# Attention scores: grouping the maxima's products by four, with the accumulator banks split three and four

## The chip, the cores and the metric

The kernel runs on all 8 cores of one Trainium2 chip, one image of the batch on each, with the same program and without any exchange between cores. The metric is the device time in microseconds of the slowest core, taken as the median over several executions.

## The reference

The computation has two layers on an input of shape (8, 56, 56, 128). The first is a spectral mixing layer. The second, which the change touches, is attention over all 3136 positions of an image, with 8 heads of 16 channels:

```python
scores = jnp.einsum('bhqd,bhkd->bhqk', q, k) / jnp.sqrt(jnp.float32(d_k))
scores = scores + _spatial_bias_matrix(spatial_bias, H, W)[None, None]
attn = jax.nn.softmax(scores, axis=-1)
ctx = jnp.einsum('bhqk,bhkd->bhqd', attn, v)
```

The spatial bias depends on the distance between the two positions, |h1 - h2| + |w1 - w2|. An output projection, the residual and a layer norm follow.

## The kernel before, in words

After the first layer (`front`), `layer1` does the attention. The image is cut into 49 blocks of 8 by 8 positions. A pass n handles one strip of seven query blocks (448 queries) for four of the eight heads; there are 14 passes (N), seven strips for each half of the heads. In a pass, 98 units each make one tile of exponentials, 128 keys (two key blocks) by 448 queries of one head, in a bank of the accumulator memory.

A unit's scores are made on TensorE by `halves` (lines 841 to 846): two products of 64 output rows each that run side by side. `bias` (line 871) writes the spatial bias into the bank with an identity as weights, `query_key` (line 881) adds the product of keys and queries. For some units (`by_vector`, line 550: heads 0 to 2 of the tiles with `t % 3 == 1`, where the strips of keys and of queries are at most three apart) `bias` makes no product, `query_key` starts the bank, and VectorE adds the bias in place (`add_bias`, line 1080; its instruction is on line 1086). ScalarE then takes the exponential from the bank into one of 14 buffers (`weights`, line 1036). `weigh` (line 906) multiplies four such tiles, one for each head, by the values, in eight products of 32 output rows, into bank 7.

The softmax needs the row maxima one pass ahead. `max_unit` (line 848) makes the query-key product the other way round, 128 queries by 448 keys, two units side by side on the two halves of the array's rows (for the last query block four small products, through `halves`). VectorE adds the bias and takes the maximum in one instruction (`maximum`, line 1076, with a short read-out instruction behind it), and after 49 pairs `join` gathers them. TensorE turns them into rows (`SIDE_ROWS`, lines 941 to 944), and ScalarE copies these beside the queries (line 1023), so that the query-key product of the next pass subtracts them.

The order is written out by hand as slots s from -54 (AHEAD = 54) on; slot s = 49 n + i is position i of pass n and has two units, 2s and 2s + 1. At each slot TensorE does `scores(s, s + 54)` (line 896): the bias of both units, the query-key product of both, then the maxima's products of pair s + 54. Then, at odd positions i from 3 on (and at 0 and 1 for the pass before), it weighs one tile, and makes a side product where one is due (`side`, line 924): projections of queries, keys and values in the ramp, rows of maxima at i = 46, the output projection at i = 28 of the later passes. For s below 0, the ramp, there are only maxima's products and sides. VectorE's order at each slot is: the bias additions of the slot's two units, the two maxima of pair s + 54, `join` where a pass is complete, an inversion at i = 13, one step of the layer norm where one is under way. ScalarE does the slot's two exponentials, a context copy at i = 2, and the copies of the sides.

The eight banks are split. A ring of four (EB = 0, RING = 4) holds scores and side products, which are used in the order of the list `ring`, so that `emptied` (called at the start of `bias`, line 875, and of `side`) waits for what stood four places earlier. Three (AB = 4, MAXIMA = 3) hold the maxima's products, where `max_unit` waits at line 858 for the maximum three units earlier. One (CB = 7) holds the context.

The twelve units of three tiles are taken in the order of THREE_TILES; the units that VectorE adds the bias to are numbers 2, 5 and 9 of them, counted from 0. Weighing at i = 6k + 3 needs the tile whose last unit is number 4 of group k, at i = 6k + 5 the one whose last is number 9.

Of the kernel before, what the change touches and what calls it, by code (L numbers as in the profile page):

```python
# [448 lines left out]
def layer1(nc, a, w, scr, out):  # L449
# [9 lines left out]
    with ExitStack() as ctx:  # L459
# [4 lines left out]
        NP = 49  # L464
        N = B * NG * NB
        LEAD = 5
        AHEAD = NP + LEAD
# [34 lines left out]
        LAST = N - 1  # L502
        ps = ctx.enter_context(nc.psum_tensor("l1_ps", [128, 8, 512], F32))

        EB, AB, CB = 0, 4, 7
        RING, MAXIMA = 4, 3

        set_up, folded_in = sem("l1_set_up"), sem("folded_in")
        crossed, across_ready, chan_used, h_mixed, blended = sem("crossed"), sem("across_ready"), sem("chan_used"), sem("h_mixed"), sem("blended")
# [40 lines left out]
        def by_vector(unit):  # L550

            n, (t, head) = unit // 98, tile_and_head(unit)
            return t < 21 and t % 3 * 2 == MIDDLE and head < HEADS_BY_VECTOR and n % NB - t // 3 + NB - 1 in MIDDLE_ROWS
# [74 lines left out]
        def weighed_at(s):  # L628

            n, i = divmod(s, NP)  # L630
            if i in (0, 1) and n >= 1:
                return [(n - 1, 23 + i)]
            if 0 <= n < N and i >= 3 and i % 2:
                return [(n, (i - 3) // 2)]
            return []
# [204 lines left out]
        def _(pe):  # L840
            def halves(bank, part, lhs, rhs, start):

                for h in range(2):
                    last = nc.tensor.matmul(ps[h * BT:(h + 1) * BT, bank, 0:CH], lhs(part, h), rhs(part, h),  # L844
                                            start=start, stop=True, skip_group_check=not start)
                return last

            def max_unit(mu):

                mp, e = divmod(mu, 2)  # L850
                n, i = divmod(mp, NP)
                g, kc, r = n // NB % NG, i // 7, i % 7
                if i == 0 and e == 0:
                    pe.wait_ge(queries_in[n % XB], (n // XB + 1) * 32)
                if n % NB == 0 and r == 0 and e == 0 and kc < len(keys_in[g]):
                    pe.wait_ge(keys_in[g][kc], 32)
                if mu >= MAXIMA:
                    pe.wait_ge(max_done, mu - MAXIMA + 1)
                part, bank, keys = slice(e * BT, e * BT + BT), AB + mu % MAXIMA, slice(kc * CH, (kc + 1) * CH)
                if r < 6:  # L860
                    head, first = r % 2 * 2 + e, r // 2 * 2 * BT
                    last = nc.tensor.matmul(ps[:, bank, 0:CH], qs[n % XB][part, head, first:first + 2 * BT], ks[g][part, head, keys],  # L862
                                            start=True, stop=True)
                else:
                    last = halves(bank, part, lambda part, h: qs[n % XB][part, 2 * h + e, (NB - 1) * BT:NB * BT],
                                  lambda part, h: ks[g][part, 2 * h + e, keys], True)
                last.then_inc(score_ready, 1)
# [3 lines left out]
            def bias(unit):  # L871

                n = unit // 98
                kb = key_blocks(tile_and_head(unit)[0])
                emptied(pe, unit)
                if by_vector(unit):
                    return
                halves(bank_of(unit), every_row, lambda part, h: id64[part, :],
                       lambda part, h: w["bias"][part, n % NB - kb[h][0] + NB - 1, NB - 1 - kb[h][1]:2 * NB - 1 - kb[h][1], :], True)

            def query_key(unit):

                n = unit // 98
                g, (t, head) = n // NB % NG, tile_and_head(unit)
                kb = key_blocks(t)
                if unit % 98 == 0:
                    pe.wait_ge(rows_copied, n + 1)
                    if n % NB == 0:
                        pe.wait_ge(beside_set[g], HG)
                heads = [head] * 2 if t < 24 else [head, 2 + head]  # L890
                last = halves(bank_of(unit), every_row,
                              lambda part, h: ks[g][part, heads[h], token0(*kb[h]):token0(*kb[h]) + BT],
                              lambda part, h: qs[n % XB][part, heads[h], :], by_vector(unit))
                last.then_inc(exp_ready, 1)

            def scores(ep, mp):

                for unit in (2 * ep, 2 * ep + 1):
                    bias(unit)
                for unit in (2 * ep, 2 * ep + 1):  # L900
                    query_key(unit)
                if mp < N * NP:
                    for mu in (2 * mp, 2 * mp + 1):
                        max_unit(mu)

            def weigh(n, t):
# [54 lines left out]
            for s in slots:  # L961
                n, i = divmod(s, NP)
                if s < 0:
                    for mu in (2 * (s + AHEAD), 2 * (s + AHEAD) + 1):
                        max_unit(mu)
                elif n < N:
                    scores(s, s + AHEAD)
                for where in weighed_at(s):
                    weigh(*where)
                if s == N * NP + I_SPREAD:  # L970

                    pe.wait_ge(ctx_copied, N)
                    nc.tensor.matmul(ps[:, CB, 0:CH], spread[:], ctx_raw[LAST % 2][:], start=True, stop=True).then_inc(sums_spread, 1)
                for what in sides_at(s):
                    side(*what)
# [85 lines left out]
        def _(dve):  # L1061
            def maximum(unit):

                n, i = divmod(unit // 2, NP)
                e, c, kc, r = unit % 2, n % NB, i // 7, i % 7
                if r < 6:
                    s0 = NB - 1 - r // 2 * 2 - PAIR_FROM
                    bias, tile = w["pair_bias"][:, kc - c + NB - 1, s0:s0 + NB, :], r * 2 + e
                else:
                    bias, tile = w["edge_bias"][:, kc - c + NB - 1, :, :], 12 + e  # L1070
                dve.wait_ge(score_ready, unit + 1)
                if unit >= 2:
                    dve.wait_ge(max_done, unit - 1)
                if i == 0 and n >= 2:
                    dve.wait_ge(neg_ready, (n - 1) * 3)
                nc.vector.tensor_tensor_reduce(summed[unit % 2][:], ps[:, AB + unit % MAXIMA, 0:CH],  # L1076
                                               bias.rearrange("p s t -> p (s t)"), 1.0, LOWEST, ALU.add, ALU.max,
                                               partial[n % 2][:, tile, kc:kc + 1]).then_inc(max_done, 1)
# [9 lines left out]
            def join(n):  # L1088

                dve.wait_ge(max_done, (n + 1) * 2 * NP)  # L1090
                if n:
                    dve.wait_ge(side_ready, side_number[SIDE_ROWS, n - 1] + 1)
                part = partial[n % 2]
                nc.vector.tensor_reduce(neg_max[:, 0:3, 0:HG], part[:, 0:12, :].rearrange("p (u j) k -> p u j k", j=HG),
                                        AX.X, ALU.max, negate=True)
                nc.vector.tensor_reduce(neg_max[0:BT, 3, 0:2], part[0:BT, 12:14, :], AX.X, ALU.max, negate=True).then_inc(neg_ready, 1)
                nc.vector.tensor_reduce(neg_max[BT:128, 3, 2:4], part[BT:128, 12:14, :], AX.X, ALU.max, negate=True).then_inc(neg_ready, 1)
                dve.wait_ge(neg_ready, n * 3 + 2)
                nc.vector.tensor_copy(neg_max[:, :, BT:BT + HG], neg_max[:, :, 0:HG]).then_inc(neg_ready, 1)
# [122 lines left out]
            for s in slots:  # L1222
                n, i = divmod(s, NP)
                mp = s + AHEAD

                for unit in (2 * s, 2 * s + 1):
                    if 0 <= s < N * NP and by_vector(unit):
                        add_bias(unit)
                if mp < N * NP:
                    maximum(2 * mp)  # L1230
                    maximum(2 * mp + 1)
                    if (mp + 1) % NP == 0:
                        join(mp // NP)
                if n >= 1 and i == 13:
                    if n - 1 < LAST:
                        invert(n - 1)
                    else:
                        divide_last()
                if n >= 1 and i == I_MIX and (n - 1) // NB % NG == 1:
                    finish = norm((n - 1) % NB, n - 1)  # L1240
                if finish:
                    next(finish, None)
# [68 lines left out]
```

## Time and profile before

| | |
|---|---|
| median of 3 runs | 1438.37 us (1434.8 to 1483.53) |
| the profiled execution | 1436.81 us |
| its span, slowest core (core 1) | 1435.0 us; the cores 1423.4 to 1435.0 us |
| mean granted clock of TensorE, core 1 | 0.949 |
| TensorE busy | 1357.0 us, 95% |
| VectorE busy | 1046.9 us, 73% |
| ScalarE busy | 765.0 us, 53% |
| GpSimd busy | 103.0 us, 7% |

The span runs from the first to the last instruction of the slowest core; the profiled execution's own time has some 2 us more around it. In the profile PE is TensorE's matmul side, PEld its weight loads, DVE is VectorE, ACT is ScalarE. A line of a timeline gives the start in us, the length in us, the engine, the line of the program, the operation, what it writes and reads, the count where several were merged, and in brackets for how long the engine had been idle and who released it. The lengths of matmuls that follow each other overlap, so intervals are best read from start to start. In rows of the chain in order of time, the first number is the start, the second the length.

### The profile page before, as it was taken

To read this page: it belongs to the slowest core of one execution; us is meant where nothing else is said; L and a number is where in the kernel's file an instruction comes from. 1 tells how busy PE (TensorE), PEld (TensorE's weight loads), DVE (VectorE), ACT (ScalarE), POOL (GpSimd) and SP (SyncE) were. 2 spreads that over 40 slices of the span, in tenths; PEclk is the share of its full clock that TensorE was granted. 3 is DMA by queue.
4 is the path that set the end of the run, shared out by engine and by line. 5 is a ranking of instruction groups with operands and counts; after the bars stand their busy time and mean duration, and the time that the engine had idled before them with its cause. 6 is when DMAs were issued, how large, how long until landed. Compare 5 with 4: busy or idle time off the path is not lost.

```text
span 1435.0 us, 28873 instructions; the slowest of 8 cores (1423.4 to 1435.0 us)
## 1 busy us (share of the span) xinstructions
PE 1357.0 (95%) x10180; PEld 490.4 (34%) x10180; DVE 1046.9 (73%) x3369; ACT 765.0 (53%) x1560; POOL 103.0 (7%) x105
## 2 busy tenths in 40 slices
PE   6797859999999999999999999999999999999995
PEld 3344422323333333333333333333333333333332
DVE  1444686787787878878787788787887888878323
ACT  1222225145666566666666666665656565565663
POOL 0011045200000000000000000000101010010101
PEclk9899865589999999999999999999999999999998
DMA  7825034200000000000000000000000000000000
GB/s 157 157 56 98 23 111 131 48 1 1 9 8 9 8 6 11 1 15 2 8 8 8 9 8 8 2 15 1 15 8 15 8 1 21 1 9 8 15 2 13
DMA packets 33607, 37.08 MB, mean 26 GB/s; under 512 B 8353, under 2 KB 30518, under 8 KB 33334
## 3 DMA queue, kind: packets, MB, share of 16 engines
q1 hardware_dynamic: 32710, 33.50, 10.1%
q10 hardware_dynamic: 752, 1.74, 0.6%
q8 instruction: 80, 1.31, 0.4%
q14 instruction: 65, 0.53, 0.1%
HBM read 26.63 MB, written 8.58 MB: 25 GB/s over the span
## 4 chain that ended last, share of the span: by engine, by line
PE 79%; DVE 4%; issue 3%; ACT 1%; POOL 0%; ACTq 0%; DVEq 0%
PE l_ps L844 40%; PE l_ps L920 21%; PE l_ps L862 14%; PE l_ps L933 1%; DVE summed L1076 1%; DVE l_ps L1086 1%; PE l_ps L936 1%; PE l_ps L949 1%; PE l_ps L953 1%; PE l_ps L950 0%; DVE x_t_sb L1203 0%; DVE partial L1076 0%; ACT ctx_raw L1044 0%; DVE recip L1200 0%; PE l_ps L938 0%
## 5 line engine op out<-in xcount | busy, mean ns | idle before, releaser
L1036 ACT ACTIVATE branch_rows<-l_ps 128x448 f32<-128x448 f32 x1372 | 663.4, 544 | 425.9 <-PE l_ps L844 289.3
L1076 DVE CUSTOM_DVE_ANT_0 summed<-l_ps,pair_bias 128x448 f16<-128x448 f32 x1176 | 676.8, 620 | 147.7 <-PE l_ps L862 146.3
L844 PE MATMUL l_ps<-qs,ks 128*64 128x448 f16 x2744 | 376.2, 353 | 0.0
L844 PE MATMUL l_ps<-bias,id 128*64 128x448 f16 x2300 | 350.9, 368 | 0.4 <-ACT qs L1023 0.4
L920 PE MATMUL l_ps<-branch_rows,v 128*32 128x448 f32 x2800 | 335.6, 551 | 3.3 <-ACT branch_rows L1036 1.6
L862 PE MATMUL l_ps<-ks,qs 64*128 64x448 f16 x1176 | 265.3, 375 | 6.2 <-DVE partial L1076 5.8
L844 PEld LDWEIGHTS l_ps<-bias,id 128*64 128x64 f16 x2300 | 94.2, 107 | 321.6 <-ACT branch_rows L1036 214.5
L1086 DVE TENSOR_TENSOR l_ps<-l_ps,middle_bias 128x448 f32<-128x448 f32 x222 | 139.5, 628 | 65.3 <-PE l_ps L844 65.3
L844 PEld LDWEIGHTS l_ps<-qs,ks 128*64 128x64 f16 x2744 | 156.5, 110 | 86.0 <-issue 0.6
L862 PEld LDWEIGHTS l_ps<-ks,qs 64*128 64x128 f16 x1176 | 75.2, 93 | 250.7 <-issue 128.3
L1076 DVE CUSTOM_DVE_ANT_0 summed<-l_ps,edge_bias 128x448 f16<-128x448 f32 x196 | 114.2, 620 | 22.6 <-PE l_ps L844 22.3
L1076 DVE DVE_READ_ACCUMULATOR2_ANT partial<- 128x1 f32 x1372 | 113.9, 83 | 0.0
L920 PEld LDWEIGHTS l_ps<-branch_rows,v 128*32 128x32 f32 x2800 | 55.0, 108 | 79.3 <-issue 62.8
L209 PE MATMUL front_ps<-samples,dft 112*112 112x448 f32 x128 | 53.5, 583 | 19.9 <-ACT odd L293 10.5
L236 PE MATMUL front_ps<-mlp_t,dft 112*120 112x448 f32 x128 | 54.0, 581 | 8.4 <-DVE samples L388 6.6
L777 POOL TENSOR_TENSOR ctx<-ctx_raw,recip 128x448 f32<-128x448 f32 x7 | 8.0, 1139 | 617.7 <-DMA recip<-inverse_scratch 617.7
L844 PE MATMUL l_ps<-ks,qs 64*64 64x448 f16 x392 | 47.2, 390 | 0.4 <-DVE partial L1076 0.4
L209 PEld LDWEIGHTS front_ps<-samples,dft 112*112 112x112 f32 x128 | 24.4, 192 | 48.6 <-issue 27.7
L789 POOL TENSOR_SCALAR res<-res,moments,newton 128x128 f32<-128x128 f32 x24 | 18.7, 793 | 278.2 <-DVE newton L1180 278.2
L236 PEld LDWEIGHTS front_ps<-mlp_t,dft 112*120 112x120 f32 x128 | 24.7, 197 | 35.4 <-issue 33.7
L1023 ACT CAST qs<-l_ps 4x448 f16<-4x448 f32 x56 | 26.5, 519 | 15.8 <-PE l_ps L944 15.3
L316 ACT COPY samples<-front_ps 56x448 f32<-56x448 f32 x16 | 8.4, 524 | 40.8 <-PE front_ps L236 40.8
(119 smaller groups left out, 532.0 us busy)
## 6 DMA issues: line engine op xcount, KB each, us to landing
stacks_scratch<-ctx SPq DMA_DIRECT2D x28, 224.0 KB, 2.4
near<-planes_scratch SPq DMA_DIRECT2D x64, 78.0 KB
qs<-stacks_scratch SPq DMA_DIRECT2D x28, 112.0 KB, 2.7
recip<-inverse_scratch SPq DMA_DIRECT2D x52, 56.0 KB, 1.9
samples<-in_z_h SPq DMA_DIRECT2D x2, 784.0 KB, 11.9
samples<-in_z_w SPq DMA_DIRECT2D x2, 784.0 KB, 19.3
mlp_t<-in_mlp_h_t SPq DMA_DIRECT2D x1, 1568.0 KB, 24.3
x_t_sb<-in_x_t SPq DMA_DIRECT2D x1, 1568.0 KB, 27.2
```

Of the source, the lines that this page charges most:

```text
L209: last = nc.tensor.matmul(ps[0:KT, 2 * (1 - odd_half) + im, 0:HALF], dft[:, odd_half, k, c0:c0 + KT], samples[:, r, odd_half, k, :], start ...
L236: last = nc.tensor.matmul(ps[0:GP + W, IB + n % 2, 0:HALF], rec[:, k, pair * 2 * GP:pair * 2 * GP + GP + W], mlp_t[:, k, hf * HALF:(hf + 1 ...
L789: last = nc.gpsimd.tensor_scalar(res[:, u, :], res[:, u, :], moments[:, u, 0:1], newton[:, 0, u:u + 1], ALU.subtract, ALU.mult)
L844: last = nc.tensor.matmul(ps[h * BT:(h + 1) * BT, bank, 0:CH], lhs(part, h), rhs(part, h), start=start, stop=True, skip_group_check=not start)
L862: last = nc.tensor.matmul(ps[:, bank, 0:CH], qs[n % XB][part, head, first:first + 2 * BT], ks[g][part, head, keys], start=True, stop=True)
L920: last = nc.tensor.matmul(ps[32 * j:32 * j + 32, CB, 0:CH], v[:, v0:v0 + 32], p[unit % PB][:], start=t == 0, stop=t == KTILES - 1, skip_gr ...
L933: last = nc.tensor.matmul(ps[:, bank, 0:CH], (wq, wk)[what - SIDE_Q][:], strip(0, CH), start=True, stop=True)
L936: nc.tensor.matmul(ps[:, bank, u * C:(u + 1) * C], strip(u), wv[:], start=True, stop=True)
L1023: last = nc.scalar.copy(qs[m % XB][beside, j, :], ps[beside, bank, 0:CH])
L1036: nc.scalar.activation(p[unit % PB][:], ps[:, bank_of(unit), 0:CH], ACT.Exp).then_inc(exp_done, 1)
L1076: nc.vector.tensor_tensor_reduce(summed[unit % 2][:], ps[:, AB + unit % MAXIMA, 0:CH], bias.rearrange("p s t -> p (s t)"), 1.0, LOWEST, AL ...
L1086: nc.vector.tensor_tensor(scores, scores, w["middle_bias"][:, row].rearrange("p s t -> p (s t)"), ALU.add).then_inc(bias_added, 1)
```

## The change

Three things change. The banks are split as three for scores and side products (RING = 3) and four for the maxima's products (AB = 3, MAXIMA = 4). The maxima's products are made at even s only, four units (the pairs s + 54 and s + 55) in one go, and VectorE takes the four maxima at even s too, after that slot's bias additions; `join` stays behind the pair that completes a pass. And each unit's bias and query-key product are made together, where both biases came first before.

```diff
--- before.py
+++ after.py
@@ -502,8 +502,8 @@
         LAST = N - 1
         ps = ctx.enter_context(nc.psum_tensor("l1_ps", [128, 8, 512], F32))
 
-        EB, AB, CB = 0, 4, 7
-        RING, MAXIMA = 4, 3
+        EB, AB, CB = 0, 3, 7
+        RING, MAXIMA = 3, 4
 
         set_up, folded_in = sem("l1_set_up"), sem("folded_in")
         crossed, across_ready, chan_used, h_mixed, blended = sem("crossed"), sem("across_ready"), sem("chan_used"), sem("h_mixed"), sem("blended")
@@ -897,10 +897,9 @@
 
                 for unit in (2 * ep, 2 * ep + 1):
                     bias(unit)
-                for unit in (2 * ep, 2 * ep + 1):
                     query_key(unit)
-                if mp < N * NP:
-                    for mu in (2 * mp, 2 * mp + 1):
+                if mp % 2 == 0 and mp < N * NP:
+                    for mu in range(2 * mp, 2 * mp + 4):
                         max_unit(mu)
 
             def weigh(n, t):
@@ -961,8 +960,9 @@
             for s in slots:
                 n, i = divmod(s, NP)
                 if s < 0:
-                    for mu in (2 * (s + AHEAD), 2 * (s + AHEAD) + 1):
-                        max_unit(mu)
+                    if s % 2 == 0:
+                        for mu in range(2 * (s + AHEAD), 2 * (s + AHEAD) + 4):
+                            max_unit(mu)
                 elif n < N:
                     scores(s, s + AHEAD)
                 for where in weighed_at(s):
@@ -1226,11 +1226,12 @@
                 for unit in (2 * s, 2 * s + 1):
                     if 0 <= s < N * NP and by_vector(unit):
                         add_bias(unit)
-                if mp < N * NP:
-                    maximum(2 * mp)
-                    maximum(2 * mp + 1)
-                    if (mp + 1) % NP == 0:
-                        join(mp // NP)
+                if mp % 2 == 0 and mp < N * NP:
+                    for pair in (mp, mp + 1):
+                        maximum(2 * pair)
+                        maximum(2 * pair + 1)
+                        if (pair + 1) % NP == 0:
+                            join(pair // NP)
                 if n >= 1 and i == 13:
                     if n - 1 < LAST:
                         invert(n - 1)
```

## Rows read from the trace of the kernel before

**Rows 1.** The page, part 1: busy us, share of the span, instructions.

```profile
PE 1357.0 (95%) x10180; PEld 490.4 (34%) x10180; DVE 1046.9 (73%) x3369; ACT 765.0 (53%) x1560; POOL 103.0 (7%) x105
```

**Rows 2.** The page, part 4: the chain that ended last, by line.

```profile
PE l_ps L844 40%; PE l_ps L920 21%; PE l_ps L862 14%; PE l_ps L933 1%; DVE summed L1076 1%; DVE l_ps L1086 1%; PE l_ps L936 1%; PE l_ps L949 1%; PE l_ps L953 1%; PE l_ps L950 0%; DVE x_t_sb L1203 0%; DVE partial L1076 0%; ACT ctx_raw L1044 0%; DVE recip L1200 0%; PE l_ps L938 0%
```

**Rows 3.** Busy time by stage: us, then each engine's busy us, clock, DMA.

```profile
216.00:296.00 80.00, 74.41 (x196) 23.75 (x195) 59.15 (x215) 25.17 (x36) 27.63 (x23) 0.50 0.28 77
296.00:1338.00 1042.00, 1040.15 (x8802) 355.85 (x8803) 853.01 (x2905) 636.82 (x1324) 36.26 (x36) 1.00 0.03 8
```

**Rows 4.** Timeline of a plain period: start us, us, engine, line, operation.

```profile
705.39 0.57 PE L844 MATMUL l_ps<-bias,id 128*64 128x448 f16 x4
...
705.80 0.55 PE L844 MATMUL l_ps<-qs,ks 128*64 128x448 f16 x4
706.19 0.98 ACT L1036 ACTIVATE branch_rows<-l_ps 128x448 f32<-128x448 f32 x2 [1.08 <-PE l_ps L844]
...
706.27 0.36 PE L862 MATMUL l_ps<-ks,qs 64*128 64x448 f16 x2
...
706.57 0.57 PE L844 MATMUL l_ps<-bias,id 128*64 128x448 f16 x4
706.67 0.62 DVE L1076 CUSTOM_DVE_ANT_0 summed<-l_ps,pair_bias 128x448 f16<-128x448 f32 x1 [0.88 <-PE l_ps L862]
...
707.45 0.36 PE L862 MATMUL l_ps<-ks,qs 64*128 64x448 f16 x2
...
707.74 0.96 PE L920 MATMUL l_ps<-branch_rows,v 128*32 128x448 f32 x8
...
708.63 0.57 PE L844 MATMUL l_ps<-bias,id 128*64 128x448 f16 x4
```

**Rows 5.** Timeline late in the last pass, no maxima left.

```profile
1376.67 0.55 PE L844 MATMUL l_ps<-qs,ks 128*64 128x448 f16 x4
1377.05 0.55 PE L844 MATMUL l_ps<-bias,id 128*64 128x448 f16 x4
1377.26 0.63 DVE L1086 TENSOR_TENSOR l_ps<-l_ps,middle_bias 128x448 f32<-128x448 f32 x1 [1.70 <-PE l_ps L844]
1377.43 0.54 PE L844 MATMUL l_ps<-qs,ks 128*64 128x448 f16 x4
1377.92 1.42 ACT L1036 ACTIVATE branch_rows<-l_ps 128x448 f32<-128x448 f32 x3 [0.31 <-DVE l_ps L1086]
1378.52 0.96 PE L920 MATMUL l_ps<-branch_rows,v 128*32 128x448 f32 x8 [0.55 <-ACT branch_rows L1036]
```

**Rows 6.** Timeline of the ramp's first maxima.

```profile
217.11 0.62 DVE L1076 CUSTOM_DVE_ANT_0 summed<-l_ps,pair_bias 128x448 f16<-128x448 f32 x1 [2.50 <-PE l_ps L862]
...
217.66 0.62 DVE L1076 CUSTOM_DVE_ANT_0 summed<-l_ps,pair_bias 128x448 f16<-128x448 f32 x1
217.80 0.55 PE L862 MATMUL l_ps<-ks,qs 64*128 64x448 f16 x1 [0.35 <-DVE partial L1076]
```

**Rows 7.** The page, part 5: the bias additions of VectorE.

```profile
L1086 DVE TENSOR_TENSOR l_ps<-l_ps,middle_bias 128x448 f32<-128x448 f32 x222 | 139.5, 628 | 65.3 <-PE l_ps L844 65.3
```

**Rows 8.** The chain in order of time: weighing blocks one group apart.

```profile
727.19 0.89 PE l_ps L920 x8
...
736.77 0.89 PE l_ps L920 x8
```

**Rows 9.** Timeline of the ramp: a side product, and VectorE after it.

```profile
261.33 1.65 PE L936 MATMUL l_ps<-wv,x_t_sb 128*128 128x128 f32 x6
...
264.11 0.62 DVE L1076 CUSTOM_DVE_ANT_0 summed<-l_ps,pair_bias 128x448 f16<-128x448 f32 x1 [1.69 <-PE l_ps L862]
```

**Rows 10.** Timeline where the rows of maxima are made and copied.

```profile
770.90 0.34 PE L943 MATMUL l_ps<-id,neg_max 128*128 128x128 f16 x3
...
771.53 1.91 ACT L1023 CAST qs<-l_ps 4x448 f16<-4x448 f32 x4
```

## The prediction

> **What bounds the kernel now.** The totals come first: TensorE is busy 95% of the span and VectorE 73% [rows 1], and the chain that ended last lies on TensorE's lines 844, 920 and 862 [rows 2]. By stages, TensorE is busy 1040 of the 1042 us of the scoring stage, at a granted clock of 1.00; the 80 us ramp ahead of it runs at 0.50 with VectorE busy 59 [rows 3]. So in the scoring stage each nanosecond between two product groups counts.
>
> I then read one period of two slots, start to start [rows 4]. Four bias products (two concurrent pairs) take 0.41, four query-key products to the next shape 0.47, a pair of maxima's products 0.30, again the scores, again maxima 0.29, the eight weighing products 0.89: 3.24 us. Where scores follow scores, a pair costs 0.19 (two in 0.38) [rows 5]. So the last pair before another shape costs 0.10 more (0.29), and in the 0.41 of the bias products the second pair after a change costs some 0.02 more (0.21). That period has five shape changes.
>
> Latencies to ScalarE and VectorE, start to start: query-key product to exponential 0.39, two exponentials 0.44 apart (0.98 for both), maxima's product to its maximum 0.40 [rows 4]. Second query-key product (1376.86) to VectorE's bias addition 0.40, from there to the exponential 0.66, from there until the waiting engine starts 0.60 [rows 5]. Maxima follow each other at 0.55 and free their bank after 0.69 [rows 6]. A bias addition takes 0.63, for 222 units [rows 7].
>
> **Where the blocks fall.** Units 2, 5 and 9 of each 12 (six slots, three periods) get their bias from VectorE where the query block is within 3 of the key block: 37 such groups of 49 in each half of the heads, 74 in all (74 x 3 = 222). Such a group takes 9.58 us now [rows 8], against 9.72 for three plain periods. Weighing stands at odd positions i of a pass, the new four maxima at even s = 49n + i. In even passes the order is scores, maxima, scores, weighing; in odd ones scores, maxima, weighing, scores.
>
> **Plain periods.** Four at a time takes out one maxima block (0.29) and puts a second pair into the other. No row shows that pair at full clock: its bounds are 0.19 (same shape) and 0.29 (as dear as a change); I take 0.21, what the second pair after a change costs elsewhere. An even pass has 3.24 - 0.29 + 0.21 = 3.16, gain 0.08. In an odd pass the two score blocks touch as well, which saves 0.10 + 0.02: 3.04; with three banks the fourth unit waits for the first one's exponential, 0.39 + 0.60 = 0.99 against 0.95: 3.08, gain 0.16. Maxima run in 58 plain periods of even and 48 of odd passes: -4.6 and -7.7 us. Bias and query-key interleaved is the same count of same-shape pairs: nothing, and if changing weights in the middle costs the 0.02 of a second pair, at most 0.06 a slot is lost.
>
> Here a rule speaks against the change. The Trainium skill, "TensorE: Matmul & The Clock Gate", Part 3, says that a weight load overlaps running matmuls only when its row group differs; the second pair of maxima uses the row groups of the first, so its load would show, and the sum would be that of the rival at 0.29. Its "TensorEngine Tiling (Array Packing)", Key Properties, says that changing the tiling mode drains the engine, which would leave the second pair at 0.19; the 0.29 against 0.19 in the rows agrees with it.
>
> **Vector groups, even pass.** Times from the first maxima products T0. VectorE starts maxima at 0.40 and is free at 0.40 + 4 x 0.55 = 2.58. Unit 2's query-key product starts at 0.51, but its bias addition is behind all four maxima: 2.58, exponential 3.24, bank free 3.83. With three banks unit 5 needs that bank. TensorE has done unit 3, weighing (1.20 to 2.09) and unit 4, wants unit 5 at 2.49 and gets it at 3.83: a stall of 1.34. The next maxima start at T1 = 4.12. Unit 5's product at 3.83 is ready for VectorE at 4.23 and its addition is now ahead of the maxima, which start at 4.86 and leave VectorE free at 7.04 (last one started 6.50, its bank free 7.19; the second pair of the next four wants it at 7.30). Unit 6 needs unit 3's exponential (4.27, wanted 4.63), unit 8 unit 5's (5.49, wanted 6.40): no wait. T2 = T1 + 0.51 (maxima) + 0.88 (scores of units 6 and 7) + 0.89 (weighing) + 0.69 (scores of 8 and 9) = 7.09. Unit 9's addition at 7.20, exponential 7.86, done 8.45; weighing wants it at 7.09 + 0.51 + 0.88 = 8.48. The next T0 is at 8.48 + 0.89 + 0.88 = 10.25. Against 9.58 that is +0.67; 37 groups: **+24.8**. Before, four banks and only two maxima in front hid this.
>
> **Vector groups, odd pass.** Unit 2's query-key product stands 0.67 ahead of the maxima's products, its addition goes first: -0.27, exponential 0.39, and VectorE is free at 0.36 for maxima that start at 0.40 anyway. Weighing ends at 1.40, unit 5's product is at 1.80, its addition waits for the maxima until 2.58, exponential 3.24. Unit 7 needs unit 4's exponential (2.01, free 2.60; wanted 2.36): 0.24. T1 = 3.08. Unit 8 wants unit 5's bank (3.83) at 4.48. Unit 9's addition waits until 5.66, exponential 6.32; unit 11 waits 0.23 for unit 8; T2 = 6.16; weighing at 6.66 waits for 6.91; unit 3 of the next group waits 0.23. Next T0 at 9.48: -0.10, 33 groups: -3.3.
>
> **The rest.** Ramp: before a side product VectorE can have one more finished product in store with four banks, 0.55 of the 1.69 us for which it idles there [rows 9]; 13 sides: -7.1, if the clock stays at 0.50. Rows of maxima: ScalarE's four copies start 0.63 after the products and take 1.91 [rows 10]. Three banks bring the second unit after next into the bank that they read and the one behind it into the bank of a unit whose exponential is behind the copies. Laid out from the rows' products in an even pass (0.30 for them, 0.88 scores, 0.89 weighing), TensorE wants the first at 2.07 and gets it near 2.56, the other is 0.1 late: 0.6 in 7 passes, +4. In odd passes maxima stand between, which covers it. Last 54 slots, without maxima: four units on three banks, 27 x 0.05 and some 0.2 in 4 groups: +2. Norm steps of the passes from 8 on stand in front of additions in four groups of even passes, 0.3 each: +1. First sides (blends on VectorE set their pace, products follow) and all DMAs: nothing; no queue is moved past another.
>
> **Sum** against the profiled execution, 1436.81 us (span 1435.0, median of the runs 1438.37): -4.6 - 7.7 + 24.8 - 3.3 - 7.1 + 4 + 2 + 1 = +9.1, so 1446 us. A median of undisturbed runs should stand like the profile's own time; I say 1445.
>
> **Rivals.** (a) Forecast, chance 0.60: gains and the 1.34 stall nearly cancel, 1445. Its own range: the second maxima pair at 0.19 takes off 0.02 in some 280 unstalled periods (6 us); each 0.2 in the latency of the stall moves 7: 1430 to 1460.
> (b) The change saves no shape-change time: the second maxima pair costs 0.29. Where nothing waits anyway (58 + 48 plain periods, two of three in 37 even groups, three in 33 odd) that is 279 x 0.08 = +22: **1467**. For it: both pairs use the same rows, and their weights are 128 columns wide. Against: bias to query-key with different weights in the same rows passes at 0.19 [rows 5]. It decides against the kernel above 0.18 for that gap with the stall as laid out. Chance 0.15.
> (c) Slower: VectorE's queue makes odd passes stall as even ones do. Place: unit 5's addition behind maxima. It decides once the addition starts 0.65 later than I lay it out (unit 8 wants the bank 0.65 after it is free), say if maxima are held by late products. Price 1.3 in 33 groups: 1445 + 43 = **1488**. For it: VectorE has 3 x 0.63 + 12 x 0.55 = 8.5 of 9.48 us in such a group. Against: every group starts with VectorE waiting for TensorE. Chance 0.08.
> (d) Faster: the bank wait is hidden, because additions come through early or are paid by idle time elsewhere: 1445 - 37 x 1.34 = **1395**. For it: the odd pass shows how little is missing. Against: VectorE takes its queue in order, and unit 2's addition is written behind the maxima. Chance 0.10.
> (e) More gain than laid out on the plain side (ramp clock back at 1.00 sooner, no waits in odd groups): **1425**. Chance 0.07.
>
> **Numbers.** Most likely 1445. The range 1410 to 1475 takes in (a), (b) and (e) and leaves out (c) and (d) with 0.18. Two per cent (29 us, 1410 and 1467) is about what a measurement can tell from no change. Faster: (d), 0.10. Slower: (c), 0.08, and the upper half of (b), 0.07: 0.15. Within: 0.75.
>
> **What would show it.** Second maxima pair 0.21 after the first (0.29: (b)). In even vector groups a wait of about 1.3 us of a query-key product of unit 5 for ScalarE's exponential, none in plain periods; such groups at 10.25, odd ones at 9.5, plain periods at 3.16 and 3.08. VectorE's bias additions starting 2 us after their products in even passes. Ramp shorter by 7. Wrong if the groups keep 9.6, if waits of 1.3 stand in odd passes, or if TensorE's clock leaves 1.00 in the scoring stage.

## The result, and the profile after

The changed kernel takes 1444.44 us (median of 7 runs; 1438.37 for the kernel before in the same call). The ratio of comparable runs is 1.0043, with a 95% interval of 1.0028 to 1.0059: slower by less than 2%. In some executions of either kernel one die runs at a lower granted clock and takes longer, and these are left out of every ratio. The profiled execution took 1443.27 us, its slowest core 1441.5, against 1436.81 and 1435.0. The forecast was 1445 in 1410 to 1475.

The sum was near, but two of its parts were off in opposite directions: the ramp gave more than forecast and the scoring stage cost more. I cut the span in two at the first bias product. **Ramp**, from the first maxima's product to there: 80.1 us on every core before, 65.1 to 68.6 after. **Scoring stage**, from there to the last weighing block: 1117.8 to 1118.2 before, 1136.1 to 1137.9 after. So the ramp gave 12 to 15 us and the scoring stage cost 18 to 20. The slowest cores can be compared directly, since what runs ahead of the ramp took them almost equally long (216.5 us before, 216.1 after).

The page after, part 1 (busy us, share of the span, instructions) and part 4 (the chain by line), beside [rows 1, 2]:

```profile
PE 1306.5 (91%) x10180; PEld 449.6 (31%) x10180; DVE 1048.8 (73%) x3369; ACT 763.4 (53%) x1560; POOL 102.4 (7%) x105
...
PE l_ps L844 31%; PE l_ps L919 17%; PE l_ps L862 8%; ACT branch_rows L1036 5%; DVE l_ps L1086 3%; DVE summed L1076 3%; DVE partial L1076 2%; PE l_ps L935 1%; PE l_ps L948 1%; ACT qs L1023 1%; PE l_ps L952 1%; PE l_ps L949 0%; DMA stacks_scratch<-ctx 0%; ACT ctx_raw L1044 0%; PE l_ps L937 0%
```

The same instructions are busy 50 us less on TensorE, in a longer span: shape changes went, and waiting came. The chain now passes through ScalarE's exponential (5%) and VectorE's bias addition (3%, from 1%).

Busy time by stage on core 1 (stretch, its length, then busy us of PE, PEld, DVE, ACT, POOL, the granted clock, DMA share, GB/s), beside [rows 3]:

```profile
206.00:286.00 80.00, 71.13 (x244) 24.63 (x244) 66.35 (x238) 30.04 (x45) 27.64 (x23) 0.61 0.31 81
286.00:1338.00 1052.00, 995.44 (x8782) 317.22 (x8780) 851.36 (x2887) 631.84 (x1316) 36.29 (x36) 1.00 0.03 8
```

TensorE was busy 1040 of 1042 us and is now busy 995 of 1052. The clock is 1.00 in the scoring stage as before, but 0.61 in the 80 us that hold the ramp, not 0.50.

Where the waiting is, by the list of waits of core 1 (us in total, times, longest):

```profile
PE l_ps L844 <- ACT branch_rows L1036: 41.7, 37, 1.4
```

A query-key product waits 37 times, once per even vector group. The timeline of one (start us, us, engine, line, operation, idle time and releaser in brackets):

```profile
450.00 0.55 PE L862 MATMUL l_ps<-ks,qs 64*128 64x448 f16 x4
450.39 0.62 DVE L1076 CUSTOM_DVE_ANT_0 summed<-l_ps,pair_bias 128x448 f16<-128x448 f32 x1 [0.63 <-PE l_ps L862]
450.48 0.11 PEld L844 LDWEIGHTS l_ps<-qs,ks 128*64 128x64 f16 x2 [0.37 <-ACT branch_rows L1036]
450.48 0.38 PE L844 MATMUL l_ps<-qs,ks 128*64 128x448 f16 x2
...
450.69 0.36 PE L844 MATMUL l_ps<-bias,id 128*64 128x448 f16 x2
...
451.17 0.96 PE L919 MATMUL l_ps<-branch_rows,v 128*32 128x448 f32 x8
...
452.27 0.36 PE L844 MATMUL l_ps<-qs,ks 128*64 128x448 f16 x2
...
452.58 0.63 DVE L1086 TENSOR_TENSOR l_ps<-l_ps,middle_bias 128x448 f32<-128x448 f32 x1
453.24 1.42 ACT L1036 ACTIVATE branch_rows<-l_ps 128x448 f32<-128x448 f32 x3 [2.53 <-DVE l_ps L1086]
453.84 0.11 PEld L844 LDWEIGHTS l_ps<-qs,ks 128*64 128x64 f16 x2 [1.64 <-ACT branch_rows L1036]
453.84 0.38 PE L844 MATMUL l_ps<-qs,ks 128*64 128x448 f16 x2 [1.21 <-ACT branch_rows L1036]
```

Unit 2's query-key product is at 450.48. Its addition starts at 452.58, 2.10 later, right behind four maxima begun at 450.39 (0.39 after their products); exponential 0.66 after that, and unit 5 gets the bank 0.60 later, at 453.84. It could have followed unit 4's product at 452.27 by 0.19: a stall of 1.38, laid out at 1.34. (The lists give less, 1.21 here, since they count idle time only from the modelled end of the product before.) The same view shows the four maxima's products: 0.48 from 450.00 to the scores, so the second pair adds 0.19 to 0.20 to the pair's 0.29 [rows 4].

In an odd pass (core 1, PE) one row among many waits, and the groups show a thing that I had not laid out:

```profile
531.14 0.55 PE L862 MATMUL l_ps<-ks,qs 64*128 64x448 f16 x4
531.62 0.96 PE L919 MATMUL l_ps<-branch_rows,v 128*32 128x448 f32 x8
...
534.22 0.36 PE L862 MATMUL l_ps<-ks,qs 64*128 64x448 f16 x2
534.52 0.38 PE L844 MATMUL l_ps<-ks,qs 64*64 64x448 f16 x4
534.83 0.96 PE L919 MATMUL l_ps<-branch_rows,v 128*32 128x448 f32 x8
...
537.91 0.96 PE L919 MATMUL l_ps<-branch_rows,v 128*32 128x448 f32 x8
...
541.27 0.96 PE L919 MATMUL l_ps<-branch_rows,v 128*32 128x448 f32 x8 [0.20 <-ACT branch_rows L1036]
```

Four maxima of one shape take 0.48. A four with an **edge pair** takes 0.61, since the edge pair's products have another shape (64*64) and the change is back inside the four. One pair in seven is an edge pair, so two fours in seven hold one. Plain periods are 3.08 (534.83 to 537.91) and 3.20 with an edge pair (531.62 to 534.83); in even passes 3.13 and 3.25.

### The profile page after: what moved, and what is told of

It is laid out like the page before. It is cut to its first block, busy times and chain, and to the rows that moved or that the text cites. A ratio compares the mean times of both kernels' runs of the same rounds, so it can differ in the third digit from the quotient of the medians.

```text
span 1441.5 us, 28800 instructions; the slowest of 8 cores (1430.4 to 1441.5 us)
## 1 busy us (share of the span) xinstructions
PE 1306.5 (91%) x10180; PEld 449.6 (31%) x10180; DVE 1048.8 (73%) x3369; ACT 763.4 (53%) x1560; POOL 102.4 (7%) x105
## 4 chain that ended last, share of the span: by engine, by line
PE 59%; issue 10%; DVE 9%; ACT 6%; DMA 0%; SPq 0%; POOL 0%; ACTq 0%; DVEq 0%; POOLq 0%
PE l_ps L844 31%; PE l_ps L919 17%; PE l_ps L862 8%; ACT branch_rows L1036 5%; DVE l_ps L1086 3%; DVE summed L1076 3%; DVE partial L1076 2%; PE l_ps L935 1%; PE l_ps L948 1%; ACT qs L1023 1%; PE l_ps L952 1%; PE l_ps L949 0%; DMA stacks_scratch<-ctx 0%; ACT ctx_raw L1044 0%; PE l_ps L937 0%
## 5 line engine op out<-in xcount | busy, mean ns | idle before, releaser
L1076 DVE CUSTOM_DVE_ANT_0 summed<-l_ps,pair_bias 128x448 f16<-128x448 f32 x1176 | 666.4, 620 | 138.6 <-PE l_ps L862 137.9
L844 PE MATMUL l_ps<-qs,ks 128*64 128x448 f16 x2744 | 468.2, 354 | 42.4 <-ACT branch_rows L1036 42.4
L844 PE MATMUL l_ps<-bias,id 128*64 128x448 f16 x2300 | 427.7, 367 | 9.2 <-ACT qs L1023 1.9
L844 PEld LDWEIGHTS l_ps<-bias,id 128*64 128x64 f16 x2300 | 128.7, 108 | 403.3 <-ACT branch_rows L1036 323.1
L862 PE MATMUL l_ps<-ks,qs 64*128 64x448 f16 x1176 | 189.7, 366 | 6.4 <-DVE partial L1076 6.1
L862 PEld LDWEIGHTS l_ps<-ks,qs 64*128 64x128 f16 x1176 | 41.5, 94 | 136.4 <-DVE partial L1076 70.5
L844 PE MATMUL l_ps<-ks,qs 64*64 64x448 f16 x392 | 40.2, 385 | 0.8 <-DVE partial L1076 0.8
```

## The experiments

Theory: VectorE's queue in even passes holds unit 2's bank, 1.34 x 37 = 50 us, which eats what the fewer shape changes give. Rivals: the three banks as such, or four products in a row as such, cost the time. All times below are medians, ratios are against the kernel before in the same call (1436 to 1438 us), and every variant computes the whole reference.

**1. The addition moved forward** (`e1_add_after_two`): on the changed kernel, the next slot's additions stand behind two of the four maxima in even passes.

```diff
+                    ahead = (2, 4)[n % 2]
+                    for number, mu in enumerate(range(2 * mp, 2 * mp + 4)):
+                        if number == ahead and s >= 0:
+                            ...  # add_bias of units 2s+2 and 2s+3, once
+                        maximum(mu)
```

> The changed kernel, with one thing moved on VectorE: in even passes the bias additions of the slot after the four maxima are taken after the second of the four, not after the fourth. Theory (the stall is the addition of unit 2 behind four maxima, and the ring of three makes unit 5 wait for it): the addition starts 2 x 0.55 = 1.09 us earlier, the wait of 1.4 us in each of 37 even groups falls to some 0.3, the group from 10.36 to about 9.3 us, the kernel from 1444 to about 1404. Rival (the loss sits in the interleaved order of bias and query-key products, or in the second pair of maxima's products): no change, 1444. Second rival (VectorE itself is the bound, so what is moved forward comes back as late maxima): the wait moves to the maxima's products, 1430 to 1444.

Measured: 1404.56 us, 0.9771 [0.9748, 0.9794]. The same place in its timeline:

```profile
448.50 0.38 PE L844 MATMUL l_ps<-qs,ks 128*64 128x448 f16 x2
...
449.51 0.63 DVE L1086 TENSOR_TENSOR l_ps<-l_ps,middle_bias 128x448 f32<-128x448 f32 x1
...
450.17 1.42 ACT L1036 ACTIVATE branch_rows<-l_ps 128x448 f32<-128x448 f32 x3 [1.44 <-DVE l_ps L1086]
450.29 0.86 PE L844 MATMUL l_ps<-qs,ks 128*64 128x448 f16 x4
...
450.77 0.11 PEld L844 LDWEIGHTS l_ps<-qs,ks 128*64 128x64 f16 x2 [0.55 <-ACT branch_rows L1036]
```

The addition starts 1.01 after its product, not 2.10, and the query-key products of units 4 and 5 stand in one row (450.29, x4): unit 5's is at 450.77, 0.48 after unit 4's where 0.19 was possible, so 0.29 of the stall is left. No product, bank or instruction was added or taken away: 40 us lay in the place of one addition in VectorE's queue. The scoring stage is 1098.3 to 1099.5.

**2. No additions on VectorE** (`e2_no_vector_bias`), on the changed kernel:

```diff
-HEADS_BY_VECTOR = 3
+HEADS_BY_VECTOR = 0
```

> The changed kernel with HEADS_BY_VECTOR = 0: TensorE makes all biases, VectorE adds none. Theory: the chain product, addition, exponential, bank is gone, so every group takes three plain periods: 9.50 in even passes (10.36 with additions) and 9.36 in odd ones (9.36 to 9.53): 37 x 0.86 + 33 x 0.1 = 35 us less, about 1409, in spite of 222 more pairs of bias products (42 us of TensorE work at 0.19). Rival (the ring of three banks costs by itself, whoever adds the bias): waits for ScalarE of over 0.3 us remain and the time stays over 1430, or rises by up to 42 us.

Measured: 1404.97 us, 0.9769 [0.975, 0.9787]; passes of 78.8 (even) and 77.4 (odd), no wait on ScalarE's exponential. TensorE makes 444 more bias products, and it is still 39 us faster: VectorE's help costs more than it gives once it stalls a bank.

**3. The new order alone** (`e3_order_alone`), on the kernel before:

```diff
                 for unit in (2 * ep, 2 * ep + 1):
                     bias(unit)
-                for unit in (2 * ep, 2 * ep + 1):
                     query_key(unit)
```

> The kernel before with only the order of its score products changed: bias, query-key of a unit, then bias, query-key of the next; the banks and the maxima are as before. Theory: same count of same-shape pairs, 0.88 us for a block as now: 1437 to 1440. Rival (each switch between bias weights and query-key weights costs 0.02): 686 slots x 0.02 to 0.04 = 14 to 28 us more, 1452 to 1466.

Measured: 1436.38 us, 0.9985 [0.9973, 0.9997]. With four banks the order is worth next to nothing, as costed.

**4. The fours at odd slots in every pass** (`e4_phase`), so that scores stand in front of the maxima everywhere: `due` is computed per slot, two pairs at odd i, one more at i = 0 of odd passes.

```diff
-                if mp % 2 == 0 and mp < N * NP:
-                    for mu in range(2 * mp, 2 * mp + 4):
-                        max_unit(mu)
+                for pair in maxima_at[ep]:
+                    max_unit(2 * pair)
+                    max_unit(2 * pair + 1)
```

> The changed kernel with the four maxima's products (and the four maxima) at odd positions i of every pass, just ahead of a weighing, not at even s; in odd passes nothing moves but one pair at the pass boundary. Theory: even passes then behave as odd ones: unit 2's addition goes ahead of the maxima, unit 5's is late without anybody waiting, groups of 9.4 in place of 10.36 (37 x 0.96 = 36 us), plain periods 3.08 in place of 3.13, the rows of maxima no longer stall: about 1405. Rival (it is not the place of the four maxima in VectorE's queue but their number): groups in even passes stay at about 10.3, 1440 or more.

Measured: 1413.93 us, 0.983 [0.9811, 0.9849]: 9 us more than expected. The stall of 1.4 is gone, which is what was asked. But even passes stay at 79.0 to 79.6 (core 1, passes without norm steps). From position 0 to 3 of an odd pass there is an extra block of maxima; where that pass begins with a vector group these two periods take 6.49 us, against 5.87 in the changed kernel. And the even vector groups have short weighing waits of the odd kind: 9.52, not the expected 9.4. I had priced the middle of a pass and not its ends.

**5. The banks alone** (`e5_banks_alone`), on the kernel before:

```diff
-        EB, AB, CB = 0, 4, 7
-        RING, MAXIMA = 4, 3
+        EB, AB, CB = 0, 3, 7
+        RING, MAXIMA = 3, 4
```

> The kernel before with only the banks split as three for scores and four for maxima; maxima two at a time and both biases first, as before. Theory (a ring of three is cheap while at most two maxima stand ahead of an addition): in a group of before unit 5's query-key product starts at 718.67 and unit 2's exponential would free the bank at 718.74, so the wait is some 0.1 us; but both biases go first there, so a bias waits more: up to 0.3 us a group. The fourth maxima bank takes away the late second product of a pair (157 ns in 171 slots, 27 us in all) and shortens the ramp by 12 to 15 as in the changed kernel. Sum about 1438 - 13 - 20 + 10 = 1415. Rival (the ring of three is what costs in the changed kernel, whatever stands in VectorE's queue): waits of a microsecond as there, 1440 to 1470.

Measured: 1445.06 us, 1.0047 [1.0024, 1.0071], against an expected 1415: a miss. The ramp shrank, but the scoring stage grew by 17 (1134.7). Its list of waits and the last pass, core 1, show why:

```profile
PE l_ps L844 <- ACT branch_rows L1036: 22.2, 86, 0.5
```

```profile
1377.91 0.38 PE L844 MATMUL l_ps<-bias,id 128*64 128x448 f16 x2
...
1378.64 0.38 PE L844 MATMUL l_ps<-bias,id 128*64 128x448 f16 x2
...
1379.22 0.38 PE L844 MATMUL l_ps<-bias,id 128*64 128x448 f16 x2 [0.20 <-ACT branch_rows L1036]
```

With both biases ahead of both query-key products, the bank of the second unit is asked for one product earlier than when each unit is finished first. In the last pass the third bank in the ring is not free in time, and a plain period takes 2.97 against 2.52 to 2.72 before. That pass is some 9 us longer. The two periods at each pass's end, where the rows of maxima are made, take 3.70 and 3.58 against 3.54 and 3.27, 6 us in 13 passes. Plain periods with maxima are 3.27 against 3.24. So the order, which makes no difference with four banks, may make one with three.

**6. The old order on the changed kernel** (`e6_biases_first`) tests that:

```diff
                 for unit in (2 * ep, 2 * ep + 1):
                     bias(unit)
+                for unit in (2 * ep, 2 * ep + 1):
                     query_key(unit)
```

> The changed kernel with the old order of the score products: bias, bias, query-key, query-key. Theory (three banks need the new order where two score blocks touch): the fourth unit's bias comes 0.38 us earlier and waits for the first unit's exponential, 0.99 - 0.57 = 0.42 us in each period of the odd passes (0.05 with the new order) and in the 27 last ones: 174 x 0.37 = 64 us; in even groups unit 4's query-key product waits too, 37 x 0.2 = 7. About 1515. Rival (the order is worth nothing, as it was with four banks): 1444.

Measured: 1502.71 us, 1.043 [1.0367, 1.0492]. Core 1, an odd pass (timeline) and the list of waits:

```profile
717.17 0.55 PE L844 MATMUL l_ps<-qs,ks 128*64 128x448 f16 x4
...
717.55 0.36 PE L844 MATMUL l_ps<-bias,id 128*64 128x448 f16 x2
...
718.17 0.38 PE L844 MATMUL l_ps<-bias,id 128*64 128x448 f16 x2 [0.26 <-ACT branch_rows L1037]
```

```profile
PE l_ps L844 <- ACT branch_rows L1037: 95.9, 197, 1.5
```

The fourth unit's bias starts 0.62 after the third's instead of 0.19. The third part of the change, free by itself, saves 59 us in this company.

**7. Additions where they fall due** (`e7_add_when_due`): as 1, behind one maximum in even and three in odd passes (the edit is shown against experiment 1).

```diff
-                    ahead = (2, 4)[n % 2]
+                    ahead = (1, 3)[n % 2]
```

> As the kernel that adds after the second maximum, but after the first one in even passes and after the third one in odd passes. Theory: in even groups unit 2's addition starts at 0.95 and the bank is free at 2.20, ahead of 2.49: the last 0.3 us of wait goes (37 x 0.3 = 11). In odd groups unit 9's addition starts 0.4 earlier, and weighing no longer waits 0.25 for it (33 x 0.25 = 8). From 1404.6 to about 1386. Rival (what is left in these groups is VectorE's total work): waits move to the maxima's products, 1400 to 1405.

Measured: 1402.78 us, 0.9745 [0.9697, 0.9793]: the 1386 did not come. Even groups fell to 9.14, odd ones are at 9.5 to 9.6, where the changed kernel has 9.36 to 9.53. The timeline of core 1, an even pass:

```profile
458.14 0.63 DVE L1086 TENSOR_TENSOR l_ps<-l_ps,middle_bias 128x448 f32<-128x448 f32 x1
...
458.67 0.61 DVE L1076 CUSTOM_DVE_ANT_0 summed<-l_ps,pair_bias 128x448 f16<-128x448 f32 x1
...
459.75 0.62 DVE L1076 CUSTOM_DVE_ANT_0 summed<-l_ps,pair_bias 128x448 f16<-128x448 f32 x1
459.94 0.11 PEld L862 LDWEIGHTS l_ps<-ks,qs 64*128 64x128 f16 x3 [0.36 <-DVE partial L1076]
459.94 0.86 PE L862 MATMUL l_ps<-ks,qs 64*128 64x448 f16 x4
...
460.44 0.09 PEld L862 LDWEIGHTS l_ps<-ks,qs 64*128 64x128 f16 x1 [0.39 <-DVE partial L1076]
```

An earlier addition makes each maximum later, and now the maxima's banks are late: the last of the four products starts at 460.44, 0.69 after the last maximum (459.75), the bank release of [rows 6]. So of the places tried for this addition none is free: behind the second or the fourth maximum the ring of scores waits, behind the first the ring of maxima. What holds the odd groups at 9.5 to 9.6 was not traced.

**8. Unit 2's bias on TensorE** (`e8_unit2_by_tensor`), on the changed kernel; VectorE keeps units 5 and 9:

```diff
-... head < HEADS_BY_VECTOR and ...
+... head in (1, 2) and ...
```

> The changed kernel with head 0 taken out of VectorE's additions: unit 2 of each group gets its bias from TensorE, units 5 and 9 stay with VectorE. Theory (the one addition that stands behind four maxima with its bank wanted soon is unit 2's): even groups lose the 1.38 wait and gain one pair of products, 10.36 to 9.17 (37 x 1.19 = 44 less), odd groups change by less than 0.2: about 1402. Rival (any of the three additions costs alike): a third of the loss goes, about 1430.

Measured: 1401.34 us, 0.9736 [0.9688, 0.9783]; even groups 9.0 to 9.14 (core 1), no wait of a query-key product for ScalarE's exponential.

**9. Banks and order without the fours** (`e9_banks_and_order`): the edits of 3 and 5 on the kernel before.

> Two thirds of the change: banks split three and four, and each unit's bias and query-key product together, but maxima two at a time in every slot, as before. Theory (the loss of the banks alone, 1445, is the first bias of the pair waiting for a bank of three; making bias and query-key together takes that wait away): the last pass goes from 2.97 to 2.60 a period (10 us), plain periods from 3.27 to 3.24 (5), the groups lose their ScalarE waits, from 9.60 to about 9.3 (20): some 1415. Then grouping by four is what costs in the changed kernel, by 25 to 30. Rival (grouping itself gains, and only its stall hides it): 1425 to 1440.

Measured: 0.9857 [0.9837, 0.9877], from two runs of 1414.16 and 1417.5 us (the median of all five is 1487.6). The scoring stage is 14 shorter than before, 1103.5 to 1103.9. On core 1 plain periods are 3.24 as before, and vector groups 9.37 against 9.58, which in 70 groups is that gain. Why the groups are shorter was not traced; the expectation of experiment 5 puts it down to the second maxima's product, late with three banks. So **two of the three parts of the change make the kernel faster by 1.4%, and the fours take it back**: +27 us from here to the changed kernel. Experiment 8 is some 15 us below this kernel, but it differs in two things, the fours and unit 2's bias. No run takes unit 2 off VectorE without the fours, so what the fours gain by themselves is not shown.

**10. Unit 2 on TensorE, and no addition in odd passes** (`e10_unit2_and_odd`):

```diff
-... head < HEADS_BY_VECTOR and ...
+... n % 2 == 0 and head in (1, 2) and ...
```

> The changed kernel with VectorE's additions kept only where they are worth something: units 5 and 9 of even passes. Unit 2 there, and all of the odd passes, get their bias from TensorE. Theory: odd passes take 77.4 us as in the kernel without additions (78.3 with them), even ones 76.6 to 78.1 as in the kernel with unit 2 on TensorE: 6 x 1.0 less than 1401.3, about 1395. Rival (the ramp and the front, which vary between executions, cover this): 1398 to 1402.

Measured: 1392.93 us, 0.9701 [0.9687, 0.9716]. This beats both kernels: 44 us below the one before, 51 below the changed one. The same stretch as above, core 1:

```profile
286.00:1338.00 1052.00, 1048.11 (x9480) 350.37 (x9480) 778.53 (x2761) 659.20 (x1390) 43.08 (x43) 1.00 0.03 8
```

TensorE is busy 1048 of 1052 us again, with more products in the same time (9480 against 8782), and VectorE has 73 us less work there.

**11. A control: unit 9 on TensorE, unit 2 left on VectorE** (`e11_unit9_by_tensor`, `head in (0, 1)`).

> The control for the kernel with unit 2 on TensorE: here it is unit 9 (head 2) that goes to TensorE, units 2 and 5 stay with VectorE, so as many additions are taken away. Theory (only unit 2's addition stalls even passes): even groups keep the 1.4 us wait and gain a pair of products (+0.1 to +0.2 each), odd ones lose the 0.28 that weighing waits for unit 9: 1440 to 1450. Rival (any addition costs alike): about 1415 to 1430.

Measured: 1443.81 us, 1.0051 [1.0034, 1.0068]. As many additions fewer as in 8, and nothing gained. Its waits, core 1:

```profile
PE l_ps L844 <- ACT branch_rows L1036: 41.8, 37, 1.4
```

The stall is there unchanged. It is unit 2's place that costs, not the number of additions.

**12. Fours on three banks** (`e12_four_on_three`): the changed kernel with `RING, MAXIMA = 4, 3` and the old bank numbers.

> The changed kernel with the old banks, four for scores and three for maxima: four maxima's products in one go on three banks. Theory: the fourth product waits until the first maximum is taken (0.40 + 0.69 = 1.09 after the first product, where it would start at 0.20), 0.89 in each of some 316 scoring periods, 281 us; the stall of the ring of three is gone (37 x 1.4 = 51), and the ramp is as before (12 more): 1444 + 281 - 51 + 12 = 1686. Rival (TensorE and VectorE overlap enough that the fourth product's wait is covered): under 1500.

Measured: 1653.84 us, 1.1514 [1.1495, 1.1534], core 1:

```profile
801.29 0.55 PE L862 MATMUL l_ps<-ks,qs 64*128 64x448 f16 x3
801.69 0.62 DVE L1076 CUSTOM_DVE_ANT_0 summed<-l_ps,pair_bias 128x448 f16<-128x448 f32 x1 [1.64 <-PE l_ps L862]
...
802.38 0.36 PE L862 MATMUL l_ps<-ks,qs 64*128 64x448 f16 x1 [0.54 <-DVE partial L1076]
802.67 0.16 PEld L919 LDWEIGHTS l_ps<-branch_rows,v 128*32 128x32 f32 x8 [0.20 <-issue]
```

The fourth product starts 0.69 after the first maximum and 1.09 after the first product, as laid out. The direction and the place were as expected, the size 32 us under it. Its ramp is 80.1 on all cores, as before the change: the fours do nothing there without the fourth bank.

## Why the prediction came out near, point by point

- **Second pair of maxima**: 0.20 at full clock, taken at 0.21; rival (b), at 0.29, falls. The pair follows on the row groups of the first, and a change of shape inside a four costs 0.12 to 0.13. The Trainium skill, "TensorEngine Tiling (Array Packing)", Key Properties, has a change of tiling mode drain the engine; by that rule only the edge fours should pay, and the trace agrees (0.48 against 0.61). The Trainium skill, "TensorE: Matmul & The Clock Gate", Part 3, lets a weight load overlap running matmuls only where its row group differs. As the prediction read it, this rule would have put every second pair near 0.29; the trace, with 0.19 to 0.20, does not bear it out.
- **Plain periods**: even 3.13 (laid out 3.16), odd 3.08 (3.08). **Missed: the edge pairs.** I took every four for one shape. With the two periods in seven that are 0.12 longer, even passes average 3.16 and odd ones 3.11; an even vector group has one such period too.
- **Even vector groups**: 10.34 to 10.36 in most, laid out 10.25: the stall (1.38 for 1.34) and its cause as laid out, and the rest of the difference is the edge pair's 0.12. 37 times +0.1 is 4 us, as much as the scoring stage is above its terms at most: +16.2 without the ramp, +18 to +20 measured. A part of the spread is the clock: on core 1 it stays at 0.50 for 9.4 us after the first bias product and the stage takes 1137.9, on core 3 for 3.1 us and it takes 1136.1. Experiments 1, 8 and 11 show the cause: move unit 2's addition, or give it to TensorE, and 40 us go; give unit 9's to TensorE and none do.
- **Odd vector groups**: 9.36 to 9.53, laid out 9.48, with the short weighing wait (0.20 at 541.27). No stall of 1.3: rival (c) falls.
- **Rows of maxima, last slots**: the two periods at an even pass's end are 3.43 and 3.49 against 3.54 and 3.27, +0.1 and not +0.6; the term of +4 was too dear by some 3. **Missed: the passes' starts.** From position 0 to 3 the two periods take 5.87 against 5.27 where an odd pass begins with a vector group (four times), and 4.90 against 5.32 where an even pass begins with plain periods behind an odd one (three times). The last pass's plain periods are 2.60, laid out 2.57.
- **The ramp is the term that was mis-sized.** I gave it -7.1, on the condition that the clock stays at 0.50. Where it does stay (the first row below is experiment 5, core 0, its whole ramp), the fourth bank gives 7.5: 72.6 us. In the changed kernel it did not stay, and the ramp gave 12 to 15. The rows from the second on are the changed kernel, core 1:

```profile
209.90:282.50 72.60, 66.94 (x197) 22.60 (x196) 59.13 (x215) 25.55 (x37) 27.64 (x23) 0.50 0.31 84
```

```profile
240.00:251.40 11.40, 11.11 (x43) 5.84 (x42) 8.86 (x31) 2.12 (x6) 10.04 (x4) 0.50 0.90 201
251.40:254.80 3.40, 2.33 (x13) 0.71 (x12) 2.93 (x13) 0.63 (x2) 0.00 (x0) 1.00 0.00 0
254.80:258.20 3.40, 3.40 (x15) 2.12 (x15) 2.61 (x10) 0.74 (x2) 0.00 (x0) 0.50 0.03 5
258.20:265.00 6.80, 4.96 (x24) 1.63 (x23) 6.80 (x27) 0.79 (x3) 0.00 (x0) 1.00 0.00 1
```

  TensorE is granted 1.00 (2.4 GHz) in the second and fourth stretch and 0.50 (1.2 GHz) ahead of them and between them. Two more stretches at 1.00 stand near the ramp's start, from 210.4 and from 217.2, 3.4 us each. At 0.50, before each rise, it is busy nearly all the time (11.11 of 11.40, 3.40 of 3.40); at 1.00 it is not, and VectorE is, all 6.80 us of the last stretch. I had named a ramp clock back at 1.00 sooner as a part of rival (e), and put (e) at 0.07. What a higher clock in mid-ramp is worth shows in experiment 9, where cores of one run differ. From 34 to 54 us into the ramp, core 0 (whole ramp 72.6) and core 1 (66.3):

```profile
251.80:272.20 20.40, 18.75 (x67) 9.32 (x68) 15.79 (x59) 2.75 (x8) 9.89 (x4) 0.50 0.48 112
```

```profile
242.40:262.80 20.40, 16.62 (x85) 7.75 (x85) 20.40 (x77) 3.54 (x11) 8.40 (x4) 1.00 0.42 91
```

  Both had 1.00 from 3 to 13 us into the ramp as well, and core 0 gained nothing by it against the 72.6 of experiment 5's core 0, which had 0.50 throughout. So the time goes with the clock in the middle of the ramp, 6 us here. In the changed kernel the 4 to 8 us more than laid out cover the 2 to 4 that the scoring stage lies above its terms. That 1445 came within 1 us of the median is therefore luck: two misses of opposite sign. That the kernel ends near its old time is the stall, as forecast.
- **Rival (d)**, the stall hidden: not in this kernel, but its 1395 is about what experiments 1 and 8 reach once the stall is taken away (1404.56, 1401.34). That they come near it is in part the ramp, which gave more there too; what those edits cost elsewhere was not summed.

What stays open: why the clock rises in some ramps and not in others. With four banks for maxima and maxima two at a time, ramps of 72.6 and of 66.4 stand beside each other on cores of one run (experiments 5 and 9). With the fours on four banks none is above 69.0 on any core of the profiled executions, so the fours may bear on it; no edit here was made to tell that apart. Nor was the 32 us of experiment 12 traced.

## What to carry to other kernels

Grouping work on one engine moves a bunched demand onto the engine behind it: before grouping, write out the queue of the consumer and look for an unrelated instruction that will stand behind the bunch, and for the buffer that it holds. Here one addition per group cost 40 us; when it was taken off that queue and given to the busier engine, the whole change came to a gain of 2.6% (experiment 8). And price parts of a change together: an order that is worth next to nothing with four banks was worth 59 us with three.

## What the runs showed of the hardware

- Products of one shape follow each other at 0.19 to 0.20 a pair whether they belong to one kind of work or two. A change of shape costs: 0.48 for four maxima's products in one shape, 0.61 with an edge pair.
- VectorE takes its queue in order, whatever is ready: the addition of a product from 450.48 started at 452.58. The Trainium skill, "TensorE: Matmul & The Clock Gate", Architectural detail, says the same of ScalarE's and VectorE's queues; the trace agrees.
- A bank passes from a maximum to the next product 0.69 after the maximum's start at full clock (experiments 7 and 12), as at 0.50 [rows 6]; a score bank 0.60 after its exponential's start [rows 5]. The rows shown here have the same values after the edits, and the stall laid out from them, 1.34, came at 1.38.
- TensorE's granted clock can change inside a ramp, between 0.50 and 1.00 within a few us, and differ between cores that run the same program (72.6 and 66.4 us of ramp in experiment 9).
